# First relation pass of a graph kernel: relation one-hots moved from VectorE to ScalarE

## The chip, the core and the metric

The kernel runs on one core of a Trainium2 chip. The metric is device time in microseconds (us), the median of several runs; lower is better. The profile is one further execution, taken by the hardware profiler. Engines are named as in the profile: PE is TensorE's matmuls and PEld its weight loads, DVE is VectorE, ACT is ScalarE, POOL is GpSimd, SP is SyncE, which here only issues DMAs.

## The reference, cut to what matters

Four graph networks follow each other on 3125 nodes and 103125 edges (64 features a node), each added to the node features and normalised. The change lies in the first one, CompGCN, in its first of two layers:

```
half = N_REL // 2                          # 100
ridx = where(edge_type < half, edge_type, edge_type - half)
for l in range(2):
    comp  = x[src] * rel_emb[l][ridx]      # one row of 64 for each edge
    agg_f = segment_sum(comp * norm * fmask, dst, num_segments=3125)
    agg_b = segment_sum(comp * norm * bmask, dst, num_segments=3125)
    x = relu(agg_f @ w_fwd[l] + agg_b @ w_bwd[l] + x @ w_loop[l])
```

The other three networks gather rows by `src` and sum them by `dst` in the same manner, on the same list of edges.

## The kernel before

Edges are sorted by destination and packed into tiles of 128. A step is 8 tiles (1024 edges), and a pass over the edges is 104 steps. The first pass (`compgcn_pass` with layer 0, called `first`) does more than the others: it also makes tables that later passes read back.

For step n the first pass does this. POOL gathers `x[src]`, 8 indirect DMAs of 128 rows each (L862); the list of rows, `gcn_index`, is a small ACT copy (L852). SP loads two rows of numbers, each repeated on all partitions: relation ids (`gcn_ids`, 100 partitions by 1024) and destinations (`gcn_dst`, 128 by 1024). A relation one-hot `gcn_rhot` (100 by 1024, f32) has a 1 where the partition's number equals the edge's id; before, DVE makes it in one operation (L1060, `relation_hot`). PE multiplies it with both layers' relation rows (L1115, 8 matmuls). ACT copies the second layer's half to `gcn_coming` (L1038, `take`), and DVE multiplies the first layer's half with the gathered rows (L1076, `compose`), then by the two edge weights (L1088). DVE also makes the edge one-hot `gcn_hot_half` in bf16 (L1066), which ACT widens to f32 (L1032, `widen`); PE sums messages with it (L911), and DVE adds the sums to `acc` (L921). ACT makes a third kind, the destination one-hot `gcn_dhot`, in two operations: the absolute difference between destination and partition number (L1025), and the rectified rest of 1 less that (L1027). SP stores edge one-hots, destination one-hots and `gcn_coming` to HBM.

The order on each engine is written out: `pipeline` calls its parts once for each step, each with a lag. Before, ACT runs, for step n: `bring_index` of n, `edge_to_dst` of n, `take` of n-1, `widen` of n-1. DVE runs `relation_hot` of n, `edge_hot` of n, `messages` of n-1, `adds` of n-3. PE runs the relation matmuls of n and the sums of n-2. The buffers of `gcn_index`, `gcn_ids`, `gcn_dst` and gathered rows are rings of 4, so ACT can make the list for step n only when the rows of step n-4 have landed; the first four lists are made ahead of the loop. `gcn_rhot` has two buffers, freed by the relation matmuls of n-2 (`rel_rows`). SP may load the ids of step n once the one-hot of n-4 is made (`rel_hot`), and SP's own order puts that load behind the stores of step n-4, the last of which waits for `take` of n-4.

The second pass (`compgcn_pass` with layer 1) gathers in the same way from `x_table`, with the same DVE work on messages and sums, but no relation one-hot and no edge one-hot: it reads stored ones.

Of the kernel before, what the change touches and what calls it, by code (L numbers as in the profile page):

```python
# [20 lines left out]
ALU = mybir.AluOpType  # L21
ACT = mybir.ActivationFunctionType
# [30 lines left out]
HALF_REL = 100  # L53
# [715 lines left out]
def pipeline(eng, *parts):  # L769


    last = max(part[0] for part in parts)
    early = max([part[0] + part[2] for part in parts if len(part) > 2], default=0)
    head = -(-max(last, early) // TURN_STEPS) * TURN_STEPS

    def at(times):
        for t in times:
            for lag, part, *count in parts:
                if 0 <= t - lag < (count[0] if count else STEPS):
                    part(Step(None, t - lag))  # L780

    at(range(head))
    with eng.Fori(head // TURN_STEPS, TURNS) as turn:
        for r in range(TURN_STEPS):
            for lag, part, *count in parts:
                if not count:
                    part(Step(turn, r - lag))
    at(range(STEPS, STEPS + last))
# [28 lines left out]
def behind_first(count, part):  # L817

    return lambda n: None if n.turn is None and n.ahead == 0 and n.r < count else part(n)
# [115 lines left out]
def compgcn_pass(nc, m, a, layer, table):  # L935
# [3 lines left out]
    with Stage(nc, f"gcn{layer}") as st:  # L939
# [5 lines left out]
        sum_ps, comp, iota = m.ps[4:6], m.ps[6][:, :].rearrange("p (b d) -> p b d", b=BATCH), m.ps[7][:, 0:P]  # L945
        if first:
            columns = EdgeColumns(nc, st, m, a)
            rel_loaded, rel_hot, rel_rows = st.sem("rel_loaded"), st.sem("rel_hot"), st.sem("rel_rows")
            taken, next_out = st.sem("taken"), ring_sem(st, "next_out", RING)
            rel = st.sb("rel", [HALF_REL, 2 * DIM])  # L950
            ids, rhot = ring_sb(st, "ids", RING, [HALF_REL, BATCH * P]), st.pair_sb("rhot", [HALF_REL, BATCH * P])
            coming = ring_sb(st, "coming", RING, [P, BATCH, DIM])
            rel_ps = [m.ps[2 * q:2 * q + 2] for q in range(TWO)]
            EACH = CHUNK // (2 * DIM)
            rel_at = lambda q, i, l: rel_ps[q][i][:, :].rearrange("p (b d) -> p b d", b=EACH)[:, :, l * DIM:(l + 1) * DIM]
            iota_put, negated, hot_made, hot_wide = st.sem("iota_put"), st.sem("negated"), st.sem("hot_made"), st.sem("hot_wide")
            dst_in, dst_far, dst_hot = ring_sem(st, "dst_in", RING), st.sem("dst_far"), st.sem("dst_hot")
            hot_out, dhot_out = ring_sem(st, "hot_out", RING), ring_sem(st, "dhot_out", RING)
            minus_row = st.sb("minus_row", [P, 1])
            half, wide = ring_sb(st, "hot_half", RING, [P, BATCH, P], BF16), ring_sb(st, "hot", TWO, [P, BATCH, P])  # L960
            dst, dhot = ring_sb(st, "dst", RING, [P, BATCH * P]), ring_sb(st, "dhot", RING, [P, BATCH * P], BF16)
        else:
            coming = ring_sb(st, "coming", RING, [P, BATCH, DIM])
            hot = Hot(m, st, TWO)
            wide = hot.full
        with nc.Block() as block:
            @block.gpsimd
            def _(pool):
                if first:
                    columns.fetch(pool)  # L970
                g.program(pool, comp_made)
# [46 lines left out]

            @block.scalar
            def _(act):  # L1020
                def edge_to_dst(n):
                    q = n.q
                    act.wait_ge(dst_in[q], n.count(16, 16))
                    wait_past(act, dhot_out[q], n.count(16, 0))
                    act.activation(dhot[q][:, :], dst[q][:, :], ACT.Abs, bias=minus_row[:, 0:1]).then_inc(dst_far, 1)  # L1025
                    act.wait_ge(dst_far, n.total(1, RING + 1))
                    act.activation(dhot[q][:, :], dhot[q][:, :], ACT.Relu, scale=-1.0, bias=m.ones[:, 0:1]).then_inc(dst_hot, 1)  # L1027

                def widen(n):
                    act.wait_ge(hot_made, n.total(1, 1))  # L1030
                    wait_past(act, summed, n.total(1, -1))
                    act.activation(wide[n.of(TWO)][:, :, :], half[n.q][:, :, :], ACT.Copy).then_inc(hot_wide, 1)  # L1032

                def take(n):
                    act.wait_ge(rel_rows, n.total(1, 1))
                    wait_past(act, next_out[n.q], n.count(16, 0))
                    for i in range(TWO):
                        ins = act.activation(coming[n.q][:, i * EACH:(i + 1) * EACH, :], rel_at(n.of(TWO), i, 1), ACT.Copy)  # L1038
                    ins.then_inc(taken, 1)

                if first:
                    act.sem_inc(dst_far, RING)
                    act.sem_inc(hot_wide, RING)
                    columns.keep_src(act)
                    bring = g.bring_index(act)
                    for r in range(RING):
                        bring(Step(None, r))
                    act.wait_ge(negated, 1)
                    pipeline(act, (0, behind_first(RING, bring)), (0, edge_to_dst), (1, take), (1, widen))
                else:  # L1050
                    hot.start(act)
                    pipeline(act, (0, g.bring_index(act)), (2, hot.widen(act, summed, ONCE)))

            @block.vector
            def _(dve):
                def relation_hot(n):
                    q = n.of(TWO)
                    dve.wait_ge(rel_in[n.q], n.count(16, 16))
                    wait_past(dve, rel_rows, n.total(1, -1))
                    dve.tensor_scalar(rhot[q][:, :], ids[n.q][:, :], m.iota_col[0:HALF_REL, 0:1], None, ALU.is_equal)\  # L1060
                        .then_inc(rel_hot, 1)

                def edge_hot(n):
                    wait_past(dve, hot_out[n.q], n.count(16, 0))
                    dve.wait_ge(hot_wide, n.total(1, 1))
                    dve.tensor_tensor(half[n.q][:, :, :], repeat(iota, BATCH), spread(m.dst_l[:, n.items()], P), ALU.is_equal)\  # L1066
                        .then_inc(hot_made, 1)

                def compose(n):
                    wait_past(dve, msg_made, n.total(2, 0))  # L1070
                    g.wait(dve, n)
                    if first:
                        dve.wait_ge(taken, n.total(1, 1))
                        for i in range(TWO):
                            part = slice(i * EACH, (i + 1) * EACH)
                            ins = dve.tensor_tensor(comp[:, part, :], g.rows[n.q][:, part, :], rel_at(n.of(TWO), i, 0), ALU.mult)  # L1076
                    else:
                        dve.wait_ge(rel_in[n.q], n.count(16, 16))
                        ins = dve.tensor_tensor(comp, g.rows[n.q][:, :, :], coming[n.q][:, :, :], ALU.mult)  # L1079
                    ins.then_inc(comp_made, 1)  # L1080

                def messages(n):
                    q = n.of(TWO)
                    compose(n)
                    dve.wait_ge(comp_made, n.total(1, RING + 1))
                    wait_past(dve, summed, n.total(1, -1))
                    for i, w in ((0, m.w_fwd), (1, m.w_bwd)):
                        dve.tensor_tensor(msg[q][:, :, i * DIM:(i + 1) * DIM], comp,  # L1088
                                          spread(w[:, n.items()], DIM), ALU.mult).then_inc(msg_made, 1)

                def adds(n):
                    dve.wait_ge(summed, n.total(1, 1))
                    add_groups(nc, dve, m, n, [sum_ps[n.of(TWO)]], 2 * DIM, added)

                dve.memset(m.acc[:, :, :], 0.0).then_inc(added, 1)
                dve.sem_inc(comp_made, RING)
                if first:
                    dve.sem_inc(rel_hot, RING)
                    columns.make(dve)
                    dve.tensor_copy(iota, m.iota_row[:, :]).then_inc(iota_put, 1)  # L1100
                    dve.tensor_single_scalar(minus_row[:, :], m.iota_col[:, :], -1.0, ALU.mult).then_inc(negated, 1)
                    dve.wait_ge(iota_put, 1)
                    pipeline(dve, (0, relation_hot), (0, edge_hot), (1, messages), (3, adds))
                else:
                    pipeline(dve, (1, messages), (3, adds))

# [1393 lines left out]
```

## Time and profile before

| | |
|---|---|
| median of 3 runs | 7930.48 us (7927.98 to 7938.15) |
| profiled execution | 7921.95 us, span 7920.2 us |
| busy over the span: PE, PEld | 4715.3 us, 3928.6 us |
| busy over the span: DVE, ACT, POOL | 3860.7 us, 1869.8 us, 5533.6 us |
| first pass, first to last gather | 76.1 to 1136.5 us |
| second pass, first to last gather | 1189.4 to 2228.3 us |

Every pass over the edges has POOL's indirect DMAs as its busiest row. The stretch at issue is the first pass, from 76 to 1138 us of the span; what stands behind it is moved as a whole by its end. The chain of waits that the profile follows back from the end covers only the last 20 us (from 7900.40 us on), so the first pass has to be read from its own rows.

### The profile page before, as it was taken

What the parts mean: (1) busy time and instruction counts of PE and PEld (TensorE: products, weight loads), DVE (VectorE), ACT (ScalarE), POOL (GpSimd) and SP (SyncE); (2) the same over time, 40 slices, a digit from 0 to 9 for tenths busy, and PEclk for the clock granted to TensorE, in tenths of its full rate; (3) what the DMA queues carried; (4) which work ended last, traced back from release to release, by engine and by line L of the source; (5) the groups of instructions that cost most, each with busy time, mean ns of one, the idle gap of its engine ahead of it and who ended that gap; (6) DMA issues with size and microseconds to landing.
All of it is one profiled execution on the core that took longest, in us unless ns stands there. A gap on an engine that the chain in (4) does not pass through costs nothing. (4 is left out here: it accounts for less than half of the span.)

```text
span 7920.2 us, 125380 instructions
## 1 busy us (share of the span) xinstructions
PE 4715.3 (60%) x34986; PEld 3928.6 (50%) x34987; DVE 3860.7 (49%) x11822; ACT 1869.8 (24%) x4891; POOL 5533.6 (70%) x5840
## 2 busy tenths in 40 slices
PE   3545453333355555567777767777666666666665
PEld 3545453333344444445555545555455555566665
DVE  5444432222241111157777767777566666444444
ACT  2333331111122222222222222222222222111111
POOL 5777757777747777647777467777477777377776
PEclk8677765555568777777787878888755555666666
DMA  5666643333323333345555355555344444245553
GB/s 158 194 197 194 191 137 87 78 78 79 79 69 94 91 92 92 78 129 168 166 168 168 110 169 168 168 168 165 94 116 116 116 116 113 80 132 131 131 132 100
DMA packets 730163, 1012.26 MB, mean 128 GB/s; under 512 B 358264, under 2 KB 399288, under 8 KB 729752
## 3 DMA queue, kind: packets, MB, share of 16 engines
q1 hardware_dynamic: 516328, 550.62, 23.4%
q0 software_dynamic: 213552, 458.86, 22.7%
q14 instruction: 227, 1.86, 0.1%
q8 instruction: 56, 0.92, 0.0%
HBM read 912.10 MB, written 96.87 MB: 127 GB/s over the span
## 5 line engine op out<-in xcount | busy, mean ns | idle before, releaser
L862 POOL DMA_INDIRECT gat_rows<-xw_table,gat_index x2496 | 2359.6, 945 | 1037.1 <-issue 723.4
L2151 PE MATMUL bank<-gat_msg_s,gat_hot 128*128 128x264 f32 (+1 forms) x4992 | 1602.6, 482 | 182.9 <-DVE acc L2073 128.6
L2151 PEld LDWEIGHTS bank<-gat_msg_s,gat_hot 128*128 128x128 f32 x4992 | 1156.6, 272 | 460.7 <-DVE acc L2073 207.9
L911 PE MATMUL bank<-gcn_msg_s,gcn_hot 128*128 128x128 f32 x3328 | 640.0, 372 | 677.8 <-DVE acc L921 654.5
L862 POOL DMA_INDIRECT att_rows<-pre_table,att_index x832 | 785.1, 944 | 361.9 <-issue 244.8
L862 POOL DMA_INDIRECT msg_rows<-pre_table,msg_index x832 | 786.4, 945 | 328.9 <-issue 251.7
L862 POOL DMA_INDIRECT gcn_rows<-x_table,gcn_index x832 | 786.5, 945 | 305.3 <-issue 253.3
L862 POOL DMA_INDIRECT gcn_rows<-in_x,gcn_index x832 | 808.1, 971 | 260.4 <-issue 248.1
L911 PEld LDWEIGHTS bank<-gcn_msg_s,gcn_hot 128*128 128x128 f32 x3328 | 609.7, 283 | 705.5 <-DVE acc L921 566.2
L2052 DVE TENSOR_TENSOR gat_msg_s<-gat_rows,bank 128x2112 f32<-128x2112 f32 (+1 forms) x312 | 622.8, 1996 | 6.8 <-ACT bank L1961 0.6
L1115 PE MATMUL bank<-gcn_rel,gcn_rhot 100*128 100x128 f32 x1664 | 316.3, 368 | 493.0 <-DVE gcn_rhot L1060 492.9
L1565 PE MATMUL bank<-msg_msg_s,msg_hot 128*128 128x129 f32 x1664 | 349.9, 395 | 406.1 <-ACT msg_msg_s L1463 224.3
L2139 PE MATMUL bank<-gat_parts,gat_dhot 128*128 128x16 bf16 x7488 | 239.4, 172 | 566.1 <-DVE gat_parts L2033 553.7
L911 PE MATMUL bank<-att_msg_s,att_hot 128*128 128x64 f32 x1664 | 336.0, 386 | 358.9 <-DVE att_msg_s L2385 356.4
L1115 PEld LDWEIGHTS bank<-gcn_rel,gcn_rhot 100*128 100x128 f32 x1664 | 292.3, 272 | 509.0 <-DVE gcn_rhot L1060 373.9
L1565 PEld LDWEIGHTS bank<-msg_msg_s,msg_hot 128*128 128x128 f32 x1664 | 324.9, 299 | 433.8 <-issue 329.7
L1493 DVE TENSOR_TENSOR msg_pre_s<-msg_rows,bank 128x512 f32<-128x512 f32 x208 | 133.6, 683 | 804.8 <-DMA msg_rows<-pre_table,msg_index 804.8
L2139 PEld LDWEIGHTS bank<-gat_parts,gat_dhot 128*128 128x128 bf16 x7488 | 218.9, 100 | 605.3 <-issue 604.9
L911 PEld LDWEIGHTS bank<-att_msg_s,att_hot 128*128 128x128 f32 x1664 | 319.6, 295 | 386.5 <-issue 250.5
L1079 DVE TENSOR_TENSOR bank<-gcn_rows,gcn_coming 128x512 f32<-128x512 f32 x104 | 73.6, 708 | 753.4 <-issue 501.2
L900 ACT ACTIVATE gat_hot<-gat_hot_half 128x1024 f32<-128x1024 bf16 x312 | 328.3, 1052 | 366.7 <-PE bank L2151 356.7
L1076 DVE TENSOR_TENSOR bank<-gcn_rows,bank 128x256 f32<-128x256 f32 x208 | 78.9, 425 | 566.5 <-issue 332.5
(327 smaller groups left out, 8509.3 us busy)
## 6 DMA issues: line engine op xcount, KB each, us to landing
gat_hot_half<-edge_hots SPq DMA_DIRECT2D x312, 256.0 KB
gat_dhot<-dst_hots SPq DMA_DIRECT2D x312, 256.0 KB
gcn_dst<-dst_rows SPq DMA_DIRECT2D x104, 512.0 KB, 7.1
gcn_ids<-rel_rows SPq DMA_DIRECT2D x104, 400.0 KB
gat_rows<-xw_table,gat_index POOLq DMA_INDIRECT x2496
edge_hots<-gcn_hot_half SPq DMA_DIRECT2D x104, 256.0 KB, 2.1
dst_hots<-gcn_dhot SPq DMA_DIRECT2D x104, 256.0 KB, 3.1
next_rows<-gcn_coming SPq DMA_DIRECT2D x104, 256.0 KB, 3.8
```

The lines of the kernel that those rows point to most:

```text
L862: pool.indirect_dma_start(self.rows[n.q][:, j, :], None, self.table, bass.IndirectOffsetOnAxis(ap=self.index[n.q][:, j:j + 1], axis=0))\
L900: act.activation(self.full[n.of(self.ring)][:, :, :], self.half[q][:, :, :], ACT.Copy).then_inc(self.widened, 1)
L911: ins = pe.matmul(place(banks, g, width), hot[:, j, :], msg[:, j, 0:width], start=j == tiles[0], stop=j == tiles[-1])
L1076: ins = dve.tensor_tensor(comp[:, part, :], g.rows[n.q][:, part, :], rel_at(n.of(TWO), i, 0), ALU.mult)
L1079: ins = dve.tensor_tensor(comp, g.rows[n.q][:, :, :], coming[n.q][:, :, :], ALU.mult)
L1115: ins = pe.matmul(rel_ps[q][j // EACH][:, at:at + 2 * DIM], rhot[q][:, j * P:(j + 1) * P], rel[:, :], start=True, stop=True)
L1493: ins = dve.tensor_tensor(pre[q][:, part, :], g.rows[n.q][:, part, :], edge_ps[q][i][:, :].rearrange("p (j d) -> p j d", j=GROUP), ALU.add)
L1565: ins = pe.matmul(place([bank_of(n, k)], g - groups[0], HID + 1), hot.full[q][:, j, :], msg[q][:, j, 0:HID + 1], start=j == tiles[0], stop ...
L2052: dve.tensor_tensor(msg[q][:, :, :].rearrange("p b (h e) -> p b h e", h=HEADS), rows[n.q][:, :, 0:wide].rearrange("p b (h e) -> p b h e", ...
L2139: ins = pe.matmul(row_ps[:, j * size:(j + 1) * size], dhot[n.q][:, j * P:(j + 1) * P], parts[q][:, n.group_at[j], k, :], start=k == 0, sto ...
L2151: ins = pe.matmul(bank_of(n, g)[:, 0:wide], hot[n.q][:, j, :], msg[q][:, j, :], start=j == n.groups[g].start, stop=j == n.groups[g].stop - 1)
```

## The change

ACT takes over `relation_hot`, with the two operations that it already uses for destinations, on 100 partitions and in f32. In ACT's order for a step the new part stands behind the index list and ahead of the destination one-hot. DVE's part is deleted. A new semaphore, `rel_far`, orders the two operations.

```
--- before.py
+++ after.py
@@ -945,7 +945,7 @@
-            rel_loaded, rel_hot, rel_rows = st.sem("rel_loaded"), st.sem("rel_hot"), st.sem("rel_rows")
+            rel_loaded, rel_far, rel_hot, rel_rows = (st.sem(name) for name in ("rel_loaded", "rel_far", "rel_hot", "rel_rows"))
@@ -1018,6 +1018,14 @@
             @block.scalar
             def _(act):
+                def relation_hot(n):
+                    q = n.of(TWO)
+                    act.wait_ge(rel_in[n.q], n.count(16, 16))
+                    wait_past(act, rel_rows, n.total(1, -1))
+                    act.activation(rhot[q][:, :], ids[n.q][:, :], ACT.Abs, bias=minus_row[0:HALF_REL, 0:1]).then_inc(rel_far, 1)
+                    act.wait_ge(rel_far, n.total(1, 1))
+                    act.activation(rhot[q][:, :], rhot[q][:, :], ACT.Relu, scale=-1.0, bias=m.ones[0:HALF_REL, 0:1]).then_inc(rel_hot, 1)
+
                 def edge_to_dst(n):
@@ -1041,25 +1049,19 @@
                     act.sem_inc(hot_wide, RING)
+                    act.sem_inc(rel_hot, RING)
...
-                    pipeline(act, (0, behind_first(RING, bring)), (0, edge_to_dst), (1, take), (1, widen))
+                    pipeline(act, (0, behind_first(RING, bring)), (0, relation_hot), (0, edge_to_dst), (1, take), (1, widen))
...
-                def relation_hot(n):
-                    q = n.of(TWO)
-                    dve.wait_ge(rel_in[n.q], n.count(16, 16))
-                    wait_past(dve, rel_rows, n.total(1, -1))
-                    dve.tensor_scalar(rhot[q][:, :], ids[n.q][:, :], m.iota_col[0:HALF_REL, 0:1], None, ALU.is_equal)\
-                        .then_inc(rel_hot, 1)
-
@@ -1095,12 +1097,11 @@
                 if first:
-                    dve.sem_inc(rel_hot, RING)
...
-                    pipeline(dve, (0, relation_hot), (0, edge_hot), (1, messages), (3, adds))
+                    pipeline(dve, (0, edge_hot), (1, messages), (3, adds))
```

ACT, before: the pass's fourth step (one-hot of destinations for step 3, `take` and `widen` of step 2) up to the first index list made inside the loop, that of step 4, on which POOL's 33rd gather waits.

```order
L1025 ACTIVATE gcn_dhot<-gcn_dst,gcn_minus_row 128x1024
L1027 ACTIVATE gcn_dhot<-gcn_dhot,ones 128x1024
L1038 ACTIVATE gcn_coming<-bank 128x256 x2
L1032 ACTIVATE gcn_hot<-gcn_hot_half 128x1024
L852 ACTIVATE gcn_index<-src_i 128x8
```

ACT, after: the same step (line numbers of the changed file: L1033 and L1035 are the destination pair, L1046 is `take`, L1040 is `widen`).

```order
L1025 ACTIVATE gcn_rhot<-gcn_ids,gcn_minus_row 100x1024
L1027 ACTIVATE gcn_rhot<-gcn_rhot,ones 100x1024
L1033 ACTIVATE gcn_dhot<-gcn_dst,gcn_minus_row 128x1024
L1035 ACTIVATE gcn_dhot<-gcn_dhot,ones 128x1024
L1046 ACTIVATE gcn_coming<-bank 128x256 x2
L1040 ACTIVATE gcn_hot<-gcn_hot_half 128x1024
L852 ACTIVATE gcn_index<-src_i 128x8
```

Two ACT operations stand ahead of the others in every step, so four such pairs, those of steps 0 to 3, now stand between the start of the loop and the list of step 4.

DVE, before: one step in the loop's head, with relation one-hot L1060 between the multiplications by the weights and the edge one-hot.

```order
L1088 TENSOR_TENSOR gcn_msg_s<-bank,w_bwd 128x8x64
L1060 TENSOR_SCALAR gcn_rhot<-gcn_ids,iota_col 100x1024
L1066 TENSOR_TENSOR gcn_hot_half<-bank,dst_l 128x1024
L1076 TENSOR_TENSOR bank<-gcn_rows,bank 128x256 x2
L1088 TENSOR_TENSOR gcn_msg_s<-bank,w_fwd 128x8x64
```

DVE, after: the same step (L1068 is the edge one-hot, L1078 `compose`, L1090 the weights).

```order
L1090 TENSOR_TENSOR gcn_msg_s<-bank,w_bwd 128x8x64
L1068 TENSOR_TENSOR gcn_hot_half<-bank,dst_l 128x1024
L1078 TENSOR_TENSOR bank<-gcn_rows,bank 128x256 x2
L1090 TENSOR_TENSOR gcn_msg_s<-bank,w_fwd 128x8x64
```

The TENSOR_SCALAR row is gone from DVE's list, in all 104 steps, and nothing else on DVE changes its place. POOL, PE and SP have the same rows as before in the same order.

## Rows read from the trace of the kernel before

**Rows 1.** Page, costliest groups, the two CompGCN passes' gathers (busy, mean ns, idle before).
```profile
L862 POOL DMA_INDIRECT gcn_rows<-in_x,gcn_index x832 | 808.1, 971 | 260.4 <-issue 248.1
...
L862 POOL DMA_INDIRECT gcn_rows<-x_table,gcn_index x832 | 786.5, 945 | 305.3 <-issue 253.3
```

**Rows 2.** One line's instructions, L862: ns min/median/max, first and last start.
```profile
L862 POOL DMA_INDIRECT gcn_rows<-in_x,gcn_index x832: 940/944/1677, 76.1 to 1136.5; - x167
L862 POOL DMA_INDIRECT gcn_rows<-x_table,gcn_index x832: 939/944/1461, 1189.4 to 2228.3; - x167
```

**Rows 3.** Windows, all engines: length, busy PE, PEld, DVE, ACT, POOL, clock, DMA, GB/s.
```profile
200.00:600.00 400.00, 210.80 (x1254) 204.70 (x1254) 168.28 (x306) 153.83 (x234) 304.53 (x314) 0.70 0.67 194
```

**Rows 4.** Waits from 97 to 1140 us: total us, times, longest.
```profile
ACT gcn_coming L1038 <- PE bank L1115: 479.4, 67, 13.4
...
ACT gcn_hot L1032 <- PE bank L911: 127.7, 76, 2.8
...
POOL gcn_rows L862 <- ACT gcn_index L852: 3.7, 12, 0.3
```

**Rows 5.** Timeline, one place amid the pass, POOL beside DVE (start us, us).
```profile
613.10 0.94 POOL L862 DMA_INDIRECT gcn_rows<-in_x,gcn_index  x1 [0.30 <-issue]
...
616.72 0.74 DVE L1060 TENSOR_SCALAR gcn_rhot<-gcn_ids,iota_col 100x1024 f32<-100x1024 f32 x1
616.84 1.44 POOL L862 DMA_INDIRECT gcn_rows<-in_x,gcn_index  x1 [0.30 <-issue]
617.38 1.22 DVE L1066 TENSOR_TENSOR gcn_hot_half<-bank,dst_l 128x1024 bf16<-128x1024 f32 x1
...
618.59 0.94 POOL L862 DMA_INDIRECT gcn_rows<-in_x,gcn_index  x1 [0.30 <-issue]
```

**Rows 6.** The relation one-hot's tile, gcn_rhot: ns min/median/max, first and last start.
```profile
L1060 DVE TENSOR_SCALAR gcn_rhot<-gcn_ids,iota_col x104: 744/746/979, 97.0 to 1120.9; 100x1024 f32<-100x1024 f32 x104
```

**Rows 7.** Windows, gathers L862 alone, ahead of the loop: length, busy, clock, DMA, GB/s.
```profile
76.00:97.00 21.00, 16.36 (x16) 1.00 0.49 121
```

**Rows 8.** The destination one-hot's tile, gcn_dhot: ns min/median/max.
```profile
L1025 ACT ACTIVATE gcn_dhot<-gcn_dst,gcn_minus_row x104: 1131/1133/1148, 98.7 to 1110.7; 128x1024 bf16<-128x1024 f32 x104
L1027 ACT ACTIVATE gcn_dhot<-gcn_dhot,ones x104: 1147/1148/1151, 99.9 to 1111.9; 128x1024 bf16<-128x1024 bf16 x104
```

**Rows 9.** Timeline of ACT at the start of the pass.
```profile
75.03 0.50 ACT L852 ACTIVATE gcn_index<-src_i 128x8 int32<-128x8 int32 x4
...
103.28 1.15 ACT L1025 ACTIVATE gcn_dhot<-gcn_dst,gcn_minus_row 128x1024 bf16<-128x1024 f32 x1 [2.24 <-DMA gcn_dst<-dst_rows]
...
105.52 0.64 ACT L1038 ACTIVATE gcn_coming<-bank 128x256 f32<-128x256 f32 x2
...
117.10 0.19 ACT L852 ACTIVATE gcn_index<-src_i 128x8 int32<-128x8 int32 x1
...
120.89 0.21 ACT L852 ACTIVATE gcn_index<-src_i 128x8 int32<-128x8 int32 x1
```

**Rows 10.** Timeline of POOL at the start of the pass.
```profile
76.06 1.68 POOL L862 DMA_INDIRECT gcn_rows<-in_x,gcn_index  x1 [7.12 <-ACT gcn_index L852]
...
96.68 1.23 POOL L862 DMA_INDIRECT gcn_rows<-in_x,gcn_index  x1 [0.30 <-issue]
...
117.09 1.32 POOL L862 DMA_INDIRECT gcn_rows<-in_x,gcn_index  x1 [0.30 <-issue]
118.71 0.94 POOL L862 DMA_INDIRECT gcn_rows<-in_x,gcn_index  x1 [0.30 <-issue]
```

**Rows 11.** Timeline of DVE at the start of the pass.
```profile
101.45 0.75 DVE L1060 TENSOR_SCALAR gcn_rhot<-gcn_ids,iota_col 100x1024 f32<-100x1024 f32 x1 [2.52 <-DMA gcn_ids<-rel_rows]
```

**Rows 12.** DMA issues from 85 to 150 us: KB each, median us to landing.
```profile
gcn_dst<-dst_rows SPq DMA_DIRECT2D x11, 512.0 KB, 12.7
```

**Rows 13.** Timeline, 809 to 823 us: list of step 73, and its first gather.
```profile
810.04 0.19 ACT L852 ACTIVATE gcn_index<-src_i 128x8 int32 x1
...
821.97 0.94 POOL L862 DMA_INDIRECT gcn_rows<-in_x,gcn_index  x1 [0.30 <-issue]
```

## The prediction

> **What bounds the kernel now.** I began with the costliest groups of the page: in each CompGCN pass POOL spends 832 gathers at 0.94 to 0.97 us plus some 0.30 us of issue between two of them [rows 1, 2]. The first gather starts at 76.1 us and the last at 1136.5, so a gather comes every 1060.4 / 831 = 1.276 us, and 8 of them make a step of 10.2 us. Next I asked whether POOL waits for anybody. In the waits of the pass it is held by the index list of ACT 12 times for 3.7 us in all, each no longer than its usual 0.3 us between gathers [rows 4]. POOL is therefore the bound: it never starves, and what lengthens one gather lengthens the pass. The others have room. From 200 to 600 us ACT is busy 153.83 of 400 us (38%), DVE 168.28 [rows 3], and what they wait for is the gathered rows or each other.
>
> The reading that matters is the comparison of the two passes. They have the same number of gathers with the same median, 944 ns, but means of 971 and 945 [rows 1, 2]. So in the first pass some gathers are much longer. The timeline shows which: while DVE runs the relation one-hot L1060 (616.72 to 617.46), the gather that starts at 616.84 takes 1.44 us; its neighbours, with other DVE work beside them (the edge one-hot L1066 among it), take 0.94 [rows 5]. Over the pass, 133 gathers overlap an L1060 and hold 21.2 us above 943 ns; the 699 that overlap none hold 2.2 us. The reverse shows too: L1060 is 744 to 979 ns long, as if it sometimes waited for POOL [rows 6]. DVE's one-hot and POOL's descriptor work keep each other out.
>
> **What the change removes.** DVE loses 104 x 0.75 us = 78 us [rows 6]. DVE is not the bound, so that by itself is worth nothing; what is worth something is the time by which it lengthened POOL's gathers. Difference of the two passes: 808.1 - 786.5 = 21.6 us [rows 1]. Not all of it goes. The first 15 gathers and the first 0.32 us of the sixteenth, which ran before L1060 first started at 97.0, took 16.36 us; 16.04 - 15 x 0.944 = 1.9 us of that is excess from the column arithmetic ahead of the loop, and stays [rows 2, 6, 7]. Over all: 808.1 - 832 x 0.944 = 22.7 us of excess, less 1.9, is 20.8 us. I take **20.8 us**; the ends are 19.7 (the difference less 1.9) and 21.6.
>
> The Trainium skill (SBUF — State Buffer, section SBUF: two separate sides) says that GpSimd and a VectorE operation in a two-port mode exclude each other on a shared port pair, and that the loser blocks for the whole instruction. Taken so, the hold could have been all of 104 x 0.746 = 78 us; the rows show 21, since a gather is held in only part of its time, and nothing more than the excess that stands in the rows can come back. The row decides.
>
> **What it adds.** ACT gets two operations a step on 100 partitions by 1024 elements. Their nearest rows are the destination pair, 1133 and 1148 ns with the same element count [rows 8]; back to back the pair takes 105.52 - 103.28 = 2.24 us [rows 9]. The f32 output instead of bf16 has no row of its own for the pair, and I take it at the same price; half as long again, it would make the start's four pairs 4 x 1.1 us dearer, which the ends of the stall below take in. A whole ACT step without a wait is 120.89 - 117.10 = 3.79 us now [rows 9], so 6.03 after, against a POOL step of 8 x 1.25 = 10.0. In the middle of the pass the added 2.24 us lie in ACT's idle time: ACT waits 479.4 us for relation matmuls and 127.7 us for the sums [rows 4], and the list of a step is ready long before its first gather, at the least 11.7 us before (step 73: made at 810.23, used at 821.97) [rows 13]. If that cover were gone, each us of delay would stop POOL for one us a step.
>
> Behind the new operations in ACT's queue stand the destination pair, `take`, `widen` and the next step's list. The loads of ids on SP now wait for ACT's `rel_hot` instead of DVE's, but stand behind the stores of the same step as before, and those wait for `take`, also ACT's. PE's relation matmuls of n wait for ACT's one-hot of n, then PE's sums, in the order as before.
>
> **The start of the pass** is where it costs. POOL has lists for 32 gathers; the list of step 4 comes from ACT, at 117.10 to 117.29, and the 33rd gather starts at 118.71 [rows 9, 10]: a lead of 1.4 us. Four new pairs now stand ahead of that list. Step by step: ACT starts at 97.1 (the ids are there, L1060 starts then [rows 6]); one-hots of relation and destination for step 0 until 101.6; ids of step 1 have landed at 101.45 [rows 11]; both pairs for step 1 until 106.1. Then `take` and `widen` of step 0, which are 3.79 - 2.24 - 0.10 = 1.45 us [rows 9], until 107.5; step 2 with its two pairs and 1.45 until 113.4; step 3 until 119.4. The list is made at 119.6, and POOL starts some 0.8 us after a list (75.03 and 0.2 us of making, then 76.06) [rows 9, 10]: 120.4. Without holds POOL would have come there at 118.71 - 0.29 - 0.38 = 118.0 [rows 10]. **The stall is 2.4 us**, once: ACT's next list comes 6.0 us later, POOL needs it 10. Ends: 0 (the loads land as before and ACT overlaps more) and 8 (loads of ids, at 12.7 us from issue to landing [rows 12], come later for steps 5 to 7 as well).
>
> **The sum.** 20.8 - 2.4 = 18.4 us. The profiled execution of 7921.95 us would become 7903.5. The runs shown have a median 8.5 us above it and spread over 10 us; from the median, 7930.48 - 18.4 = **7912.1 us**. What stands behind the pass is moved by its end and does not change. 0.2% is 15.9 us, about what a measurement of this kernel can tell from no change, so the forecast lies only just beyond it.
>
> **The rivals.** *The start eats more.* In the head of the loop the DMA engines are full, and ACT, now waiting for ids and destinations in one queue, may be late for the lists of steps 4 to 7 each: four times 2.4 us is 9.6, a net gain of 11.2, 7919. For it: the slow landings [rows 12]. Against it: after step 4 ACT gains 4 us on POOL in each step.
>
> *The hold does not go.* If POOL were held by any operation that reads and writes as much as L1060, ACT's new pair would hold it in DVE's place, and only the 2.4 us stay: 7933, no change that can be told. Against it: the destination pair runs 104 times in this pass already, with twice the time, and gathers beside it keep 944 ns.
>
> *ACT becomes the bound*, which is the way to slower. The place is the order on ACT: pairs, then `take` waiting for PE's relation matmuls, then `widen` waiting for PE's sums, then the next list. If those waits stay at their present size on top, a step is 6.03 + (479.4 + 127.7) / 104 = 11.9 us [rows 4]; the point from which it decides is 10.2, the step now. Price: 104 x (11.9 - 10.2) = 177 us: 8107. Against it: those waits exist because ACT runs ahead of the gathers, so the new work should shrink them before it delays a list.
>
> The Trainium skill (ScalarE: Activation LUTs, section Rules for kernel authors) advises VectorE, not ScalarE, for work like rectifying and adding. By engine time it is right here: 2.24 us for 0.75, and 104 x 1.49 = 155 us more, 8085 if ACT's time were the pass's time; the rows show ACT idle for 62% of the stretch, so this stays a form of the last rival.
>
> **How the numbers follow.** Forecast 0.72, larger stall 0.15, no release 0.08, ACT as bound 0.05. Of the forecast's 0.72, some 0.08 fall below a gain of 15.9 us by the bounds and the spread of runs. So faster by over 0.2%: 0.64; within 0.2%: 0.08 + 0.15 + 0.08 = 0.31; slower by over 0.2%: 0.05. The range reaches down to a full 21.6 us without stall and half the spread of runs below that, 7903, and up to the larger stall with the same half spread, 7925.
>
> **What would show it.** Right: the gathers from `in_x` have a mean near 946 ns and none of 1.3 us or more behind 97 us; the last of them starts some 18 us earlier; one wait of POOL for `gcn_index` of about 2 us near 120 us and no other; the second pass as before; ACT's new pair near 1.13 and 1.15 us. Wrong: gathers still at 971 ns (no release); several waits of POOL for `gcn_index` (start, or ACT as bound); or new operations well over 1.2 us. The whole would be wrong if what follows the first pass changed its length.

## The result, and the profile after

The kernel after takes 7917.73 us (median of 11 runs, 7893.6 to 7925.55) where the kernel before takes 7933.03 us (11 runs, 7927.98 to 7938.15): a ratio of 0.9978, 95% interval 0.997 to 0.9986. The medians lie 15.3 us apart. The forecast was 7912.1 us, 5.6 us too low, and its range holds the time.

The page of after, costliest groups (busy us, mean ns | idle before), answers to [rows 1]; the first row is the GAT network's passes, which come later:

```profile
L862 POOL DMA_INDIRECT gat_rows<-xw_table,gat_index x2496 | 2359.3, 945 | 1047.3 <-issue 733.1
...
L862 POOL DMA_INDIRECT gcn_rows<-x_table,gcn_index x832 | 786.5, 945 | 292.6 <-issue 253.3
...
L862 POOL DMA_INDIRECT gcn_rows<-in_x,gcn_index x832 | 787.0, 946 | 263.5 <-issue 249.6
```

The mean gather of the first pass has come down from 971 to 946 ns, next to the 945 of the second pass; 808.1 - 787.0 = 21.1 us of POOL's time are gone. The instructions of line L862 of after (ns min/median/max, first and last start) answer to [rows 2]:

```profile
L862 POOL DMA_INDIRECT gcn_rows<-in_x,gcn_index x832: 940/944/1691, 76.3 to 1118.5; - x167
L862 POOL DMA_INDIRECT gcn_rows<-x_table,gcn_index x832: 940/944/1457, 1158.8 to 2197.5; - x167
```

The last gather starts at 1118.5 instead of 1136.5 us. The maximum of 1691 ns is one of the first 16 gathers; behind 97 us none takes more than 0.961 us.

ACT's side: the window from 200 to 600 us, all engines (length, busy PE, PEld, DVE, ACT, POOL, clock, DMA, GB/s; answers to [rows 3]), and the new pair in the tile `gcn_rhot`:

```profile
200.00:600.00 400.00, 226.45 (x1280) 220.83 (x1280) 145.38 (x270) 245.04 (x322) 302.46 (x321) 0.69 0.69 198
```

```profile
L1025 ACT ACTIVATE gcn_rhot<-gcn_ids,gcn_minus_row x104: 1132/1133/1148, 96.7 to 1088.7; 100x1024 f32<-100x1024 f32 x104
L1027 ACT ACTIVATE gcn_rhot<-gcn_rhot,ones x104: 1147/1147/1151, 97.9 to 1089.8; 100x1024 f32<-100x1024 f32 x104
```

ACT is busy 245.04 of 400 us instead of 153.83. The waits from 97 to 1140 us (total us, times, longest; answers to [rows 4]):

```profile
ACT gcn_coming L1046 <- PE bank L1116: 243.4, 62, 9.4
ACT gcn_hot L1040 <- PE bank L911: 125.9, 66, 2.7
...
POOL gcn_rows L862 <- ACT gcn_index L852: 4.3, 5, 3.1
```

`take` waits 479.4 - 243.4 = 236 us less, which is what the new pairs take (104 x 2.24 = 233 us): they lie in time in which ACT stood idle. POOL now waits once for a list, at the start of the pass. ACT there, and POOL (start us, us), answering to [rows 9, 10]:

```profile
102.21 1.15 ACT L1025 ACTIVATE gcn_rhot<-gcn_ids,gcn_minus_row 100x1024 f32<-100x1024 f32 x1 [0.85 <-DMA gcn_ids<-rel_rows]
...
119.98 0.21 ACT L852 ACTIVATE gcn_index<-src_i 128x8 int32<-128x8 int32 x1
...
126.01 0.20 ACT L852 ACTIVATE gcn_index<-src_i 128x8 int32<-128x8 int32 x1
```

```profile
116.95 0.94 POOL L862 DMA_INDIRECT gcn_rows<-in_x,gcn_index  x1 [0.30 <-issue]
121.02 0.95 POOL L862 DMA_INDIRECT gcn_rows<-in_x,gcn_index  x1 [3.12 <-ACT gcn_index L852]
```

The list of step 4 is made at 119.98 and the 33rd gather starts at 121.02 behind a gap of 3.12 us, 2.8 longer than the usual 0.30. From 119.98 to 126.01 is one ACT step without a wait, 6.03 us.

### The profile page after: what moved, and what is told of

Same layout as the page of the kernel before. It is cut to its first block and busy times, and to the rows that moved or that the text cites. A ratio compares the mean times of both kernels' runs of the same rounds, so it can differ in the third digit from the quotient of the medians.

```text
span 7901.1 us, 125484 instructions
## 1 busy us (share of the span) xinstructions
PE 4724.1 (60%) x34986; PEld 3941.9 (50%) x34987; DVE 3795.4 (48%) x11718; ACT 2093.4 (26%) x5099; POOL 5512.3 (70%) x5840
## 5 line engine op out<-in xcount | busy, mean ns | idle before, releaser
L862 POOL DMA_INDIRECT gat_rows<-xw_table,gat_index x2496 | 2359.3, 945 | 1047.3 <-issue 733.1
L862 POOL DMA_INDIRECT att_rows<-pre_table,att_index x832 | 785.2, 944 | 362.0 <-issue 243.8
L862 POOL DMA_INDIRECT msg_rows<-pre_table,msg_index x832 | 786.5, 945 | 330.5 <-issue 252.0
L862 POOL DMA_INDIRECT gcn_rows<-x_table,gcn_index x832 | 786.5, 945 | 292.6 <-issue 253.3
L862 POOL DMA_INDIRECT gcn_rows<-in_x,gcn_index x832 | 787.0, 946 | 263.5 <-issue 249.6
L1078 DVE TENSOR_TENSOR bank<-gcn_rows,bank 128x256 f32<-128x256 f32 x208 | 79.1, 426 | 619.9 <-issue 350.2
```

What stands on the lines that cost most here:

```text
L862: pool.indirect_dma_start(self.rows[n.q][:, j, :], None, self.table, bass.IndirectOffsetOnAxis(ap=self.index[n.q][:, j:j + 1], axis=0))\
```

## The experiments

**The theory.** Gathers were held by DVE's operation L1060, because of where and how that operation reads; the change gains by taking it off DVE. A hold is the time by which such a gather is longer than 944 ns, the median. **The first rival:** any DVE operation on these data holds gathers while it runs. **The second:** the gain comes with something else that the change moved (ACT's order, the loads, the semaphores). Beyond that it was open what the stall at the start costs, and what the few held gathers of the second pass are.

The kernels ran in two groups, on two chips; each ratio is to runs of before in the same group (medians of before: 7959.92 us beside e1 to e4, 7940.34 beside e5 to e8). A pass in this table reaches from its first gather's start to its last gather's end, in the profiled execution:

| kernel | first pass, us | its mean gather, ns | second pass, us | its mean gather, ns | ratio to before |
|---|---|---|---|---|---|
| before, after | 1061.3, 1043.1 | 971, 946 | 1039.8, 1039.7 | 945, 945 | after: 0.9978 [0.997, 0.9986] |
| e1: DVE, one input in PSUM | 1040.6 | 946 | 1054.7 | 963 | 0.9979 [0.997, 0.9988] |
| e2: DVE, two inputs in SBUF | 1084.4 | 999 | 1058.2 | 967 | 1.0039 [1.0025, 1.0052] |
| e3: after, eight lists ahead | 1040.2 | 946 | 1058.0 | 967 | 0.9988 [0.9979, 0.9997] |
| e4: after, and a DVE operation for nobody | 1065.3 | 973 | 1062.0 | 972 | 1.0002 [0.9993, 1.0011] |
| e5: before, second pass's product from PSUM | 1061.5 | 971 | 1038.2 | 943 | 0.999 [0.9981, 1.0] |
| e6: e1 and e5 | 1042.1 | 948 | 1040.1 | 946 | 0.9955 [0.9941, 0.9968] |
| e7: before once more | 1062.9 | 973 | 1052.3 | 960 | single run, 7946.72 us |
| e8: after once more | 1042.5 | 946 | 1050.0 | 958 | 0.9982 [0.9973, 0.9991] |

**e1: the one-hot stays on DVE, but the column it is compared with is read from PSUM.** From before:

```
+        col_ps = m.ps[7][:, P:P + 1]
...
-  dve.tensor_scalar(rhot[q][:, :], ids[n.q][:, :], m.iota_col[0:HALF_REL, 0:1], None, ALU.is_equal)
+  dve.tensor_tensor(rhot[q][:, :], ids[n.q][:, :], col_ps[0:HALF_REL, 0:1].to_broadcast([HALF_REL, BATCH * P]), ALU.is_equal)
...
+  dve.tensor_copy(col_ps, m.iota_col[:, :]).then_inc(iota_put, 1)
```

> The kernel before, with the relation one-hot still on DVE, but as a comparison of two tensors, the ids in SBUF and the partition number from one PSUM column, spread over the row. It should take about as long as the edge one-hot L1066 (1.2 us) instead of 0.75. Theory (only the 0.75 us form of the operation, which delivers two results a cycle, shuts POOL out): the gathers of the first pass have a mean of 945 to 947 ns, the pass from first to last gather ends 20 us earlier without a stall near 120 us, and the ratio to the kernel before is near 0.9975. Rival (any DVE operation that reads that tile holds POOL, in proportion to its length): 21 us x 1.2 / 0.75 = 34 us of excess instead of 21, ratio 1.0015. Rival (what counted was DVE's time, which now rises by 0.45 us a step): ratio at or above 1.000.

The page and the tile `gcn_rhot` of e1:

```profile
L862 POOL DMA_INDIRECT gcn_rows<-in_x,gcn_index x832 | 786.9, 946 | 261.0 <-issue 249.1
```

```profile
L1061 DVE TENSOR_TENSOR gcn_rhot<-gcn_ids,bank x104: 1210/1214/1221, 97.1 to 1101.0; 100x1024 f32<-100x1024 f32 x104
```

DVE works longer on it, 1.214 for 0.746 us, and 174 gathers overlap it, yet none is held: 786.9 us in all. The first rival falls: an operation of 1.214 us beside gathers holds none of them if it reads in this way. Nor was it DVE's time that counted. The gain is that of after (0.9979), with nothing moved to ACT.

**e2: the same edit, but the column is read from SBUF.**

```
+  dve.tensor_tensor(rhot[q][:, :], ids[n.q][:, :], m.iota_col[0:HALF_REL, 0:1].to_broadcast([HALF_REL, BATCH * P]), ALU.is_equal)
```

> As the run with the PSUM column, but the partition number is spread from its column in SBUF, so that the DVE operation has two SBUF inputs. The gathers read their lists from SBUF. Theory A (one result a cycle leaves POOL alone): mean of the gathers 945 to 947 ns, ratio near 0.9975. Theory B (a second SBUF input takes the path that POOL needs, as the two-result form does): excess of 21 us or more, up to 34 us, ratio 1.000 to 1.002.

The page and the tile `gcn_rhot` of e2:

```profile
L862 POOL DMA_INDIRECT gcn_rows<-in_x,gcn_index x832 | 831.2, 999 | 260.3 <-issue 249.6
```

```profile
L1060 DVE TENSOR_TENSOR gcn_rhot<-gcn_ids,iota_col x104: 1215/1218/1291, 96.2 to 1143.4; 100x1024 f32<-100x1024 f32 x104
```

The duration is e1's (1.218 us); only the memory of the second input differs, and 44.1 us of holds are there, double those of before. That is Theory B, by more than it allowed: 34 us and a ratio of 1.002 were its upper ends, and the ratio is 1.0039. So both the fast form of before (0.746 us for 1024 elements) and this slow form with both inputs in SBUF hold gathers, and the slow form with one input in PSUM does not. The timeline of e2 at two places shows that the hold depends on which of the two starts first:

```profile
342.30 0.94 POOL L862 DMA_INDIRECT gcn_rows<-in_x,gcn_index  x1 [0.30 <-issue]
343.26 1.22 DVE L1060 TENSOR_TENSOR gcn_rhot<-gcn_ids,iota_col 100x1024 f32<-100x1024 f32 x1
343.55 1.74 POOL L862 DMA_INDIRECT gcn_rows<-in_x,gcn_index  x1 [0.30 <-issue]
...
364.58 0.94 POOL L862 DMA_INDIRECT gcn_rows<-in_x,gcn_index  x1 [0.30 <-issue]
364.64 1.22 DVE L1060 TENSOR_TENSOR gcn_rhot<-gcn_ids,iota_col 100x1024 f32<-100x1024 f32 x1
365.83 0.96 POOL L862 DMA_INDIRECT gcn_rows<-in_x,gcn_index  x1 [0.30 <-issue]
```

At 343.55 a gather starts 0.29 us into the operation and takes 1.74 us; its extra 0.80 us is what was left of the operation, 343.26 + 1.22 - 343.55 = 0.93, less 0.13. At 364.58 the gather was there first and keeps its 0.94 us; the next starts when the operation has 0.03 us left.

**e3: after, with the lists of eight steps made ahead of the loop instead of four.**

```
-  g = Gather(nc, m, st, table, DIM)
+  g = Gather(nc, m, st, table, DIM, 2 * RING if first else RING)
...
-                    for r in range(RING):
+                    for r in range(2 * RING):
...
-  pipeline(act, (0, behind_first(RING, bring)), (0, relation_hot), ...
+  pipeline(act, (0, behind_first(2 * RING, bring)), (0, relation_hot), ...
```

> The changed kernel with eight index lists made ahead of the loop instead of four (the ring of lists has eight places in the first pass). Theory (the one stall of 2.8 us at the start comes from the list of step 4 standing behind four new pairs on ACT): no wait of POOL for the list above 0.3 us, first to last gather 1040.3 us instead of 1043.1, ratio to the kernel before 0.3 thousandths lower than the changed kernel's, which the times alone cannot tell. Rival (loads of ids or the sums hold POOL at the start): the stall stays at 2 to 3 us, at the 33rd gather or at one of the next.

The waits of e3 from 97 to 1140 us:

```profile
POOL gcn_rows L862 <- ACT gcn_index L852: 1.2, 4, 0.3
```

The stall is gone, and the first pass is 1043.08 - 1040.24 = 2.8 us shorter than after's and 2.2 shorter than e8's, which is what the one long gap in each took beyond 0.30 (3.12 us in after, 2.56 in e8). So the stall comes from the index list, and the loads of ids and the sums do not hold POOL there. The whole does not show it: 0.9988 with an interval of 0.9979 to 0.9997 overlaps after's. The second pass is 18 us longer in this execution than in after's, for the reason that e7 shows.

**e4: after, and DVE does the old operation again, on buffers that nobody else touches.**

```
+  def same_again(n):
+      wait_past(dve, spared, n.total(1, 0))
+      dve.tensor_scalar(spare[:, :], still[:, :], m.iota_col[0:HALF_REL, 0:1], None, ALU.is_equal).then_inc(spared, 1)
...
-  pipeline(dve, (0, edge_hot), (1, messages), (3, adds))
+  pipeline(dve, (0, same_again), (0, edge_hot), (1, messages), (3, adds))
```

> The changed kernel, with DVE's old operation done in addition, in its old place in DVE's order, from a constant tile into a spare one that nobody reads or waits for. Theory (the operation's presence on DVE, not who makes the one-hot, lengthens the gathers): mean of the gathers back to 970 ns, about 21 us of excess, first to last gather about 1063 us, ratio to the kernel before 1.000 to 1.001. Rival (the order on ACT and PE made the gain): gathers stay at 946 ns, first to last 1043 us, ratio 0.998.

The page of e4, and the tile `gcn_spare`:

```profile
L862 POOL DMA_INDIRECT gcn_rows<-in_x,gcn_index x832 | 809.9, 973 | 262.4 <-issue 251.8
```

```profile
L1068 DVE TENSOR_SCALAR gcn_spare<-gcn_still,iota_col x104: 744/748/975, 97.2 to 1124.8; 100x1024 f32<-100x1024 f32 x104
```

Everything else that the change did is still there, and the gain is gone: 1.0002, with 139 gathers overlapping the operation and 21.3 us of holds (20.8 above this execution's own median of 947 ns), before's 133 and 21.1. No data and no semaphore tie this operation to a gather. That ends the second rival: the whole gain is the operation's absence from DVE.

**e7: before once more, and what the second pass hides.** Nothing is edited.

> The kernel before, unchanged, for a trace of it on the chip of this group of runs. Theory (a gather that starts while DVE runs an operation of the two-result form, or one with two SBUF inputs, waits until that operation is over): first pass again near 971 ns a gather. The second pass has such an operation too (the product of gathered rows and the stored rows, 0.70 us); whether gathers start under it depends on where it falls in their cycle, so its mean is either 945 ns, as in the trace of before, or 963 to 972, as in the four experiments so far, and the whole is longer by 15 to 22 us in the second case.

The page of e7, second pass; then the timeline of e7 and that of the first profile of before at one step each, DVE's product L1079 (both of its inputs in SBUF) beside POOL:

```profile
L862 POOL DMA_INDIRECT gcn_rows<-x_table,gcn_index x832 | 799.0, 960 | 303.7 <-issue 253.3
```

```profile
1412.34 0.70 DVE L1079 TENSOR_TENSOR bank<-gcn_rows,gcn_coming 128x512 f32<-128x512 f32 x1 [7.48 <-issue]
1412.39 1.46 POOL L862 DMA_INDIRECT gcn_rows<-x_table,gcn_index  x1 [0.30 <-issue]
```

```profile
1421.38 0.94 POOL L862 DMA_INDIRECT gcn_rows<-x_table,gcn_index  x1 [0.30 <-issue]
1421.45 0.70 DVE L1079 TENSOR_TENSOR bank<-gcn_rows,gcn_coming 128x512 f32<-128x512 f32 x1 [7.70 <-issue]
```

In e7 the product starts 0.05 us ahead of the gather, which takes 1.46 us; in the first profile it starts 0.07 us behind and does nothing. Of the 12.5 us between the second passes of the two executions, 1052.3 and 1039.8 us, 10.0 are such holds, decided by a tenth of a microsecond between two engines; the other 2.5 are e7's gathers, which take 947 ns throughout. Its mean of 960 ns lies just below the 963 to 972 expected for the held case.

**e5: before, with the second pass's product reading a copy that ACT puts into PSUM.**

```
+  def lift(n):
+      act.wait_ge(rel_in[n.q], n.count(16, 16))
+      act.wait_ge(comp_made, n.total(1, RING - 1))
+      act.activation(lift_ps[n.of(TWO)][:, :], coming[n.q][:, :, :].rearrange("p b d -> p (b d)"), ACT.Copy).then_inc(lifted, 1)
...
-  ins = dve.tensor_tensor(comp, g.rows[n.q][:, :, :], coming[n.q][:, :, :], ALU.mult)
+  dve.wait_ge(lifted, n.total(1, 1))
+  ins = dve.tensor_tensor(comp, g.rows[n.q][:, :, :], lift_ps[n.of(TWO)][:, :].rearrange("p (b d) -> p b d", b=BATCH), ALU.mult)
```

> The kernel before, with one change in the second pass: ACT copies the stored rows into PSUM (two banks in turn), and DVE's product reads them there, so that it has one SBUF input. Theory (the second SBUF input holds POOL in the second pass): second pass 945 ns a gather and 1039 to 1041 us from first to last whatever the chip; ratio 0.998 where the unchanged kernel has 963 to 972 ns there, 1.000 where it has 945. Rival (another cause of the longer second pass, such as the chip or the DMA engines): mean and length of the second pass as in the unchanged kernel of this group.

The page of e5, and line L1055, ACT's copy:

```profile
L862 POOL DMA_INDIRECT gcn_rows<-x_table,gcn_index x832 | 785.0, 943 | 306.2 <-issue 253.2
...
L862 POOL DMA_INDIRECT gcn_rows<-in_x,gcn_index x832 | 808.3, 971 | 260.6 <-issue 246.9
```

```profile
L1055 ACT ACTIVATE bank<-gcn_coming x104: 601/601/602, 1192.6 to 2211.1; 128x512 f32<-128x512 f32 x104
```

The second pass has no held gather left, and the first is before's. The pass is 1052.3 - 1038.2 = 14.1 us shorter than e7's, 11.1 us of it e7's holds and most of the rest e7's 947 ns; the median time only 7.8 us (0.999, interval up to 1.0). The holds that it removes vary between executions: above their own median the second pass's gathers sum to 1.1 us in the first profile of before, 11.1 in e7 and 20.7 in e4. One profile need not stand for the runs.

**e6: e1 and e5 together.**

> Both passes freed: the first pass compares with the PSUM column on DVE, the second reads the stored rows from PSUM. Theory: both passes 945 to 947 ns a gather, both near 1040 us from first to last, and the two gains add up: 21 us and, where the unchanged second pass is held, 15 to 22 us more, ratio 0.995 to 0.9975. Rival (gains are taken back later by the stages behind): ratio above 0.998.

The page of e6:

```profile
L862 POOL DMA_INDIRECT gcn_rows<-in_x,gcn_index x832 | 788.7, 948 | 260.7 <-issue 247.6
L862 POOL DMA_INDIRECT gcn_rows<-x_table,gcn_index x832 | 786.8, 946 | 308.8 <-issue 253.4
```

Against e7 the two passes are 20.8 and 12.2 us shorter, 33.0 together, and the median is 7940.34 - 7906.1 = 34.2 us shorter. That the two agree so well is partly luck: the profiled executions themselves, 7946.72 and 7922.17 us, lie only 24.6 apart, with the stretch between the passes 5.0 us longer in e6. By its ratio this is the fastest kernel of the study; it beats both before and after, and leaves the relation one-hot on DVE.

**e8: after once more.**

> The changed kernel again. In its first trace the node stage between the two CompGCN passes took 39 us at the full TensorE clock, in the five other traces 51 to 53 us. Theory (that stage's clock is chance, no part of the change): 51 to 53 us here, first pass 1043 us from first to last with one stall of about 3 us, ratio 0.998. Rival (the change raises the clock there): 39 to 42 us again, ratio 0.997 or lower.

0.9982 [0.9973, 0.9991]: the gain holds in the second group of runs, 12.7 us of medians. The first pass is 1042.5 us, 20.4 below e7's (of which 2.5 are e7's gathers of 947 instead of 944 ns throughout, see the end), with one stall again. e8 was also there for the short stretch between the two passes, which in after's first profile is 39.4 us, in before's 52.0. The windows of that stretch (columns as above), before, after and e8 in this order:

```profile
1137.40:1189.40 52.00, 41.16 (x166) 34.50 (x166) 8.06 (x17) 6.79 (x17) 0.00 (x1) 0.57 0.07 17
```

```profile
1119.40:1158.80 39.40, 28.45 (x166) 24.35 (x166) 8.06 (x17) 6.78 (x17) 0.07 (x2) 0.80 0.09 22
```

```profile
1118.60:1170.50 51.90, 41.09 (x166) 34.43 (x166) 8.05 (x17) 6.79 (x17) 0.00 (x0) 0.59 0.07 17
```

The same 166 matmuls run at a mean granted clock of 0.80 in after's first profile and of 0.57 and 0.59 in the other two, so between the two levels of 1.2 and 2.4 GHz with more of the upper one. e8 is the same program as after and has before's length; e3 has 51.5 us. The change did not bring this; one execution did.

## Why the prediction was right, point by point

**The released holds**, 20.8 us forecast: 21.1 measured, and e4 shows that they are the operation's. That 1.9 us ahead of the loop stay was right too: the first 16 gathers of after hold 1.9 us, all that is left. That the column arithmetic makes them was not tested.

The Trainium skill (SBUF — State Buffer, section SBUF: two separate sides) names as the DVE operations that exclude GpSimd those of a two-port mode, and those with two SBUF inputs where GpSimd reads SBUF too. Both held gathers here, if the fast form of before is taken for the first kind by its time (0.746 us, e2's 1.218), and an operation of neither kind, the slow form with one input in PSUM, held none (e1). Its lock for the whole instruction shows on one side only: a gather that starts amid the operation waits for nearly all that is left of it (343.55 in e2), but in e2 one that was there first does not stop the operation (364.64). The 78 us that the prediction draws from that lock are too much even so, since a held gather waits for the rest of an operation and not for the whole.

**The stall at the start**, 2.4 us forecast with ends of 0 and 8: 2.8 in after, 2.3 in e8. The making of the list of step 4 was worked out to start at 119.4 and started at 119.98. The 0.6 us are the wait for the ids of step 1 until 102.21 (0.85 us), where the sum had counted on 101.45 and on ACT being free at 101.6. Without the wait for the list POOL would have started its 33rd gather at 118.19 instead of the 118.0 worked out, which leaves 0.4 us. The other lists came in time, as 6.03 us of ACT against POOL's 10 said; with that the rival *the start eats more* falls.

**ACT's price**: 1.133 and 1.147 us as forecast, nothing extra for f32. The rival *ACT becomes the bound* rested on the waits staying on top of the work. One of the two did stay (125.9 of 127.7 us, for the sums), the other shrank by 236 us, and the step stayed below POOL's. *The hold does not go* falls by the mean of 946 ns.

**The size.** The net of the first pass is 18.2 us, for 18.4. The whole gained 15.3 us by the medians, and the interval of the ratio, 11 to 24 us, holds 18.4. The forecast's 5.6 us split in two: 2.5 are the base, since the median of before over 11 runs is 7933.03 and not the 7930.48 shown, and 3.1 the gain. That the profiled execution of after comes out at 7902.68 us against a forecast 7903.5 is partly luck: its difference from before's, 19.3 us, contains 12.6 us of the clock between the passes, which pushes one way, and some 10 us more of idle time of POOL ahead of the GAT network's gathers (1047.3 us, 1037.1 before), which push the other way.

**What failed** is the sentence that what stands behind the pass is moved and does not change. The page of before has for the GAT network's gathers, beside 1047.3 us of idle time in after:

```profile
L862 POOL DMA_INDIRECT gat_rows<-xw_table,gat_index x2496 | 2359.6, 945 | 1037.1 <-issue 723.4
```

The first GAT pass is 1045.7 us long in after, 1040.7 in before. POOL has five single gaps of 0.95 to 1.9 us there in place of 0.30; four of them stand ahead of gathers 209, 401, 593 and 785 (counted from 0), 192 apart. The longest, in after's timeline:

```profile
4152.81 0.94 POOL L862 DMA_INDIRECT gat_rows<-xw_table,gat_index  x1 [0.42 <-issue]
4155.61 0.94 POOL L862 DMA_INDIRECT gat_rows<-xw_table,gat_index  x1 [1.86 <-issue]
```

The second GAT pass is 2.0 us longer too. In the first GAT pass of e1, e3, e5 and e8 there are five or six gaps over 0.5 us, in before and e2 one, in e4, e6 and e7 none. No experiment changed anything in that pass, and what sets them stays open. The relation one-hot on DVE does not decide it: e5 and e7 both have it in its old form, with five gaps and none, and e1 and e6 both have the form with PSUM, with six and none. The three executions without a gap are those whose gathers take 3 ns longer throughout (see the end); why is not shown. Also not in the sum were the holds of the second pass, about 1 us in both first profiles and 11 to 21 us in e1, e2, e3, e4, e7 and e8. They make the median a poorer measure of this change than the pass alone.

## What to carry to other kernels

Compare the mean of an engine's instruction with its median, pass by pass: an engine that never waits may still be slowed inside its instructions, and the difference times the count is what can come back. Before moving a DVE operation that holds GpSimd's gathers to another engine, look for another way of reading: one input in PSUM cost DVE 0.47 us a step here and freed the gathers as completely as the move. ACT, idle for 62% of the stretch, took such work for nothing in the middle of the loop, but at the loop's head, where an engine has no lead yet, count every instruction up to the first thing the bound engine waits for.

## What the runs showed of the hardware beyond that

**A held gather follows a simple sum.** One that starts under the DVE operation is lengthened by what is left of the operation less 0.13 us: 56 such gathers in before (0.122 to 0.140), 77 in e2 (0.123 to 0.132), 25 in the second pass of e7 (0.134 to 0.140 above its own median of 947 ns). The sum has an edge: a gather that starts almost together with the operation, 0.02 to 0.08 us behind it in before (nine of them), is not held at all, and there it is the operation that is lengthened, to 0.81 us at most; in e2 three such cases show, up to 0.03 us behind. Holds of this kind grow faster than the operation: from 0.746 to 1.218 us, 1.63 times, they went from 14.7 us (before's 21.1 less the 6.4 of the next paragraph) to 44.1, 3 times.

**The fast form has a second place where it collides.** The timeline of before, two places:

```profile
356.91 0.94 POOL L862 DMA_INDIRECT gcn_rows<-in_x,gcn_index  x1 [0.30 <-issue]
357.39 0.97 DVE L1060 TENSOR_SCALAR gcn_rhot<-gcn_ids,iota_col 100x1024 f32<-100x1024 f32 x1
358.15 1.03 POOL L862 DMA_INDIRECT gcn_rows<-in_x,gcn_index  x1 [0.30 <-issue]
...
663.18 1.17 POOL L862 DMA_INDIRECT gcn_rows<-in_x,gcn_index  x1 [0.30 <-issue]
663.48 0.75 DVE L1060 TENSOR_SCALAR gcn_rhot<-gcn_ids,iota_col 100x1024 f32<-100x1024 f32 x1
```

At 663.48 the operation starts 0.30 us into a gather, and that gather is lengthened to 1.17 us; at 357.39 it starts 0.48 us into one, and the operation itself is lengthened, to 0.97 us, and so reaches into the next gather. In before 34 gathers were held in this second way, 6.4 us in all, where the operation started 0.11 to 0.46 us into them; in e2, whose two inputs lie in SBUF but whose form is the slow one, none was.

**A gather's own time differs between executions**: the median of the first two passes is 944 ns in most and 947 in e4, e6 and e7, whose later passes have 3 ns more too; 832 x 3 ns = 2.5 us a pass. What sets it was not looked into.
